# Fewer warm-up products, first gate released earlier, and a rearranged routing chain in an eight-core attention and expert kernel

**Trace summary.** The page is one execution under the profiler, slowest core; times in us unless marked ns, Lnnn a source line. Parts: engine busy times, 40 slices in busy tenths (PEclk is TensorE's granted clock), DMA queues, the critical chain, the costliest instruction groups (busy, mean ns, idle before and its releaser), DMA issues.

```text
span 68.3 us, 1457 instructions; the slowest of 8 cores (67.5 to 68.3 us)
## 1 busy us (share of the span) xinstructions
PE 63.1 (92%) x508; PEld 61.3 (90%) x508; DVE 43.0 (63%) x122; ACT 29.8 (44%) x61; POOL 38.8 (57%) x45
## 2 busy tenths in 40 slices
PE   3995999899999999999999999999999999999920
PEld 3994999799999999999989988999998999999910
DVE  1146899996644659668996666786999544340330
ACT  0706466692463276326834823475333335030110
POOL 5144361599535087989960998179406789808000
PEclk9999999999999999999999999999999999999999
DMA  0858999999988999999982000000000000000011
GB/s 0 170 113 229 259 332 292 288 349 298 158 101 253 290 333 353 328 337 355 345 315 102 5 0 0 0 0 0 10 0 0 5 0 10 0 0 0 0 38 38
DMA packets 5015, 9.74 MB, mean 143 GB/s; under 512 B 656, under 2 KB 2192, under 8 KB 5008
## 3 DMA queue, kind: packets, MB, share of 16 engines
q1 hardware_dynamic: 4720, 9.57, 47.2%
q10 hardware_dynamic: 288, 0.07, 0.5%
HBM read 9.51 MB, written 0.13 MB: 141 GB/s over the span
## 4 chain that ended last, share of the span: by engine, by line
PE 76%; DMA 8%; DVE 8%; issue 2%; SPq 2%; ACT 1%
PE psum L271 20%; PE psum L238 15%; PE psum L239 13%; PE psum L240 13%; PE psum L286 8%; DMA stage<-w_all 8%; DVE w_lo L185 2%; PE psum L334 2%; DVE lr L581 2%; PE psum L352 1%; PE psum L280 1%; PE psum L361 1%; PE psum L311 1%; SPq L216 1%; SPq L217 1%
## 5 line engine op out<-in xcount | busy, mean ns | idle before, releaser
L185 POOL TENSOR_TENSOR w_lo<-stage,w_hi 128x512 fp32r<-128x512 f32 (+1 forms) x21 | 26.0, 1253 | 14.6 <-ACT w_hi L415 14.5
L238 PE MATMUL psum<-x,w_hi 128*128 128x256 f32 x88 | 26.8, 304 | 0.6 <-POOL w_lo L185 0.4
L240 PE MATMUL psum<-x,w_lo 128*128 128x256 f32 x88 | 24.8, 282 | 0.0
L239 PE MATMUL psum<-x,w_hi 128*128 128x256 f32 x88 | 24.8, 282 | 0.0
L545 DVE TENSOR_TENSOR h<-s_buf,psum 128x512 f32<-128x512 f32 x22 | 15.0, 686 | 11.1 <-PE psum L240 9.9
L421 ACT ACTIVATE s_buf<-psum 128x512 f32<-128x512 f32 x22 | 13.1, 596 | 19.5 <-PE psum L240 19.5
L238 PEld LDWEIGHTS psum<-x,w_hi 128*128 128x128 f32 x88 | 16.7, 190 | 1.3 <-DVE x L615 0.5
L271 PE MATMUL psum<-stage,h 128*128 128x128 f32 x128 | 16.9, 275 | 0.0
L239 PEld LDWEIGHTS psum<-x,w_hi 128*128 128x128 f32 x88 | 16.8, 191 | 0.0
L240 PEld LDWEIGHTS psum<-x,w_lo 128*128 128x128 f32 x88 | 16.7, 190 | 0.0
L415 ACT CAST w_hi<-stage 128x512 fp32r<-128x512 f32 (+1 forms) x24 | 13.5, 581 | 6.9 <-DMA stage<-w_all 6.9
(11 more groups left out here) (106 smaller groups left out, 42.9 us busy)
## 6 DMA issues: line engine op xcount, KB each, us to landing
stage<-w_all SPq DMA_DIRECT2D x20, 384.0 KB, 14.9
stage<-w_all SPq DMA_DIRECT2D x2, 256.0 KB, 5.5
col_sb<-columns SPq DMA_DIRECT2D x1, 322.0 KB, 10.2
stage<-w_all SPq DMA_DIRECT2D x2, 128.0 KB, 4.2
x_sb<-x SPq DMA_DIRECT2D x1, 128.0 KB, 10.3
bqk_bc<-bias_row SPq DMA_DIRECT2D x1, 128.0 KB, 12.8
xT_sb<-xT SPq DMA_DIRECT2D x1, 128.0 KB, 14.5
outT<-yT SPq DMA_DIRECT2D x2, 64.0 KB, 1.6
```

The costliest lines, as they stand in the source:

```text
L185: eng.tensor_tensor(cut(w_lo, c % W_RING, piece), cut(stage, c, piece), cut(w_hi, c % W_RING, piece).bitcast(F32), ALU.subtract).then_inc( ...
L238: nc.tensor.matmul(dst, hi, pair[:, 0, :], start=True, stop=False)
L239: nc.tensor.matmul(dst, hi, pair[:, 1, :], start=False, stop=False)
L240: return nc.tensor.matmul(dst, lo, pair[:, 0, :], start=False, stop=True)
```

**Old kernel.**

- time, three runs: 70.74 us (70.5 to 71.21)
- profiled execution's own time: 70.04 us
- its span, slowest core (5): 68.3 us; cores 67.5 to 68.3
- PE busy: 63.1 us (92%)
- DVE / ACT / POOL busy: 43.0 / 29.8 / 38.8 us
- PE in slices 9 to 38 of the page's 40: 9 tenths or more in all
- chain that ended last: PE 76%, DMA 8%, DVE 8%
- granted TensorE clock: 1.0 on six cores, 0.996 and 0.999 on the others

**Computes.**

```python
xn = _layernorm(x, axis=-1)
s = _L0_attn_ref(xn, ...)          # its own layernorm, then attention over channels
# _L0_ffn_ref: 16 experts, 352 hidden units, each token weighed over its top 8
logits = x @ router_w.T
topk_vals, topk_idx = jax.lax.top_k(logits, TOP_K)
topk_w = jax.nn.softmax(topk_vals, axis=-1)
dense_w = zeros((T, E)).at[arange(T)[:, None], topk_idx].add(topk_w)
g = jnp.einsum('th,efh->etf', x, gate_w)
u = jnp.einsum('th,efh->etf', x, up_w)
h = jax.nn.silu(g) * u
out_e = jnp.einsum('etf,ehf->eth', h, down_w)
out = jnp.einsum('te,eth->th', dense_w, out_e)
...
g = _silu(_L0_ffn_ref(xn, ...))
x = x + s * g
```

**Patch.** Two of the ten warm-up products go, and the two between the transposes and the first gate as well. `gate(n)` waits for the high half of its weights alone; the waits for the low half of the tokens and of the weights move behind its first and second product. The router computes hi·hi and hi·lo as one product of 32 columns, so four products instead of six, and VectorE adds the two parts itself (a copy and an addition, then the top 8 from SBUF). GpSimd computes the reciprocal deviation of each chunk by itself. VectorE makes `w_lo` of pair 3 and multiplies pair 1 (`hidden(1)`) in the middle of the routing, before its second half.

```diff
-WARM_UP, WARM_MID, WARM_END = 10, 0, 2
+WARM_UP, WARM_MID, WARM_END = 8, 0, 0
...
             def split(dst, n, k):
                 w = n % W_RING
                 for b in range(2):
-                    last = product(dst[:, b * T:(b + 1) * T], w_hi[:, w, k, b, :], w_lo[:, w, k, b, :], x2)
+                    out, hi, lo = dst[:, b * T:(b + 1) * T], w_hi[:, w, k, b, :], w_lo[:, w, k, b, :]
+                    nc.tensor.matmul(out, hi, x2[:, 0, :], start=True, stop=False)
+                    if n == 0 and k == 0 and b == 0:
+                        pe.wait_ge(s_xlo, CH)
+                    nc.tensor.matmul(out, hi, x2[:, 1, :], start=False, stop=False)
+                    if k == 0 and b == 0:
+                        wait_lo(pe, n, 1)
+                    last = nc.tensor.matmul(out, lo, x2[:, 0, :], start=False, stop=True)
                 return last
...
                 if n == 0:
-                    pe.wait_ge(s_xlo, CH)
-                wait_lo(pe, n, 1)
+                    pe.wait_ge(s_xhi, CH)
+                pe.wait_ge(s_whi, hi_count(n) - len(pieces(n)) + 1)
...
                 for j in range(CH):
-                    last = product(misc[:, j * E:(j + 1) * E], x2[:, 0, half(j)], x2[:, 1, half(j)], rt2)
+                    parts = misc[:, 2 * j * E:2 * (j + 1) * E]
+                    nc.tensor.matmul(parts, x2[:, 0, half(j)], rt2.rearrange("p s e -> p (s e)"), start=True, stop=False)
+                    last = nc.tensor.matmul(parts[:, 0:E], x2[:, 1, half(j)], rt2[:, 0, :], start=False, stop=True)
...
-            rstd_of(0, CH)
+            for j in range(CH):
+                rstd_of(j, j + 1)
...
-                for j in range(CH):
-                    nc.vector.max(top8[:, j, :], logits[:, j, :])
-                step(nc.vector.tensor_copy(lg[:, :, :], logits))
-
-                nc.vector.scalar_tensor_tensor(out=ea[:, :, :], in0=logits, scalar=-1.0,
+                step(nc.vector.tensor_copy(lg[:, :, :], parts[:, :, 0, :]))
+                step(nc.vector.tensor_tensor(lg[:, :, :], lg[:, :, :], parts[:, :, 1, :], ALU.add))
+                for j in range(CH):
+                    last = nc.vector.max(top8[:, j, :], lg[:, j, :])
+                step(last)
+
+                nc.vector.scalar_tensor_tensor(out=ea[:, :, :], in0=lg[:, :, :], scalar=-1.0,
...
                 step(nc.vector.tensor_tensor(lr[:, :, :], lr[:, :, :], lg[:, :, :], ALU.not_equal))
+
                 hidden(0)
+                split_lo(dve, DVE_LO[1])
+                hidden(1)
                 dve.wait_ge(s_lexp, 1)
...
-            dve.wait_ge(s_rstd, 1)
             for j in range(CH):
+                dve.wait_ge(s_rstd, j + 1)
...
-            for c in range(AHEAD):
-                if not lo_on_pool(c):
-                    split_lo(dve, c)
+            split_lo(dve, DVE_LO[0])
             routing()
...
-                if n > 0:
+                if n > 1:
                     hidden(n)
-                for c in ahead(n):
-                    if not lo_on_pool(c):
-                        split_lo(dve, c)
```

More of the change, by code:

```diff
@@ L235, in _ @@
         def _(pe):
[L236 to L240, removed]
             def split(dst, n, k):
@@ L510, in _ @@
                     rstd_of(CH, LT)
-                    pool.wait_ge(s_rstd, 2)
+                    pool.wait_ge(s_rstd, CH + 1)
                     step(nc.gpsimd.tensor_tensor(r2[:, :], mv[:, :, 1], rstd[:, :], ALU.mult))
@@ L569, in routing @@
                 dve.wait_ge(s_logit, 1)
-                logits = misc[:, 0:CH * E].rearrange("p (j e) -> p j e", e=E)
+                parts = misc[:, 0:2 * CH * E].rearrange("p (j s e) -> p j s e", s=2, e=E)
+                step(nc.vector.tensor_copy(lg[:, :, :], parts[:, :, 0, :]))
+                step(nc.vector.tensor_tensor(lg[:, :, :], lg[:, :, :], parts[:, :, 1, :], ALU.add))
                 for j in range(CH):
-                    nc.vector.max(top8[:, j, :], logits[:, j, :])
-                step(nc.vector.tensor_copy(lg[:, :, :], logits))
-                nc.vector.scalar_tensor_tensor(out=ea[:, :, :], in0=logits, scalar=-1.0,
+                    last = nc.vector.max(top8[:, j, :], lg[:, j, :])
+                step(last)
+                nc.vector.scalar_tensor_tensor(out=ea[:, :, :], in0=lg[:, :, :], scalar=-1.0,
                                                in1=top8[:, :, 0:1].broadcast_to([P, CH, E]),
```

**Effect.** Change in run time: +2.4%.

The changed kernel takes 72.66 us (median of five, 72.09 to 73.05) against 70.97 us for the kernel before in the same runs: 1.024 times as long, interval 1.016 to 1.033. Ratios and their intervals compare executions in which neither half of the chip was disturbed, while medians count all of them, so a ratio can differ from that of the medians. The profiled execution took 73.05 us.

The account below looks back on a forecast made before the run. TensorE was taken to bound the kernel from first gate to last down product; about 1.5 us lost to the slow clock, less 0.8 to 1.1 won back, gave about 0.4 us later: 71.1 us, range 70.3 to 71.9.

Parts of the forecast that it names:

- TensorE bounds the kernel and the first microseconds go straight into the end.: TensorE, first gate (6.90 us) to last down product (near 65.3): first gate's start, router's length and wait before gate 3 move the end.
- Cores still at 1.2 GHz begin the experts there for up to 3 us more, about 1.5 us of work.: Start of the experts, shorter warm-up: cores like core 4 probably at 1.2 GHz up to 3 us more, costing about 1.5 us.
- The 0.4 us of the sum: Whole kernel, slowest core: about 0.4 us later, from 1.5 us of clock loss against 0.8 to 1.1 won back.
- The gains and the idle time win back 0.8 to 1.1 us.: On cores that begin the experts at 1.2 GHz: the change's gains and TensorE's idle time recover some 0.8 to 1.1 us.
- The stall before gate 3: TensorE's 0.28 us wait for VectorE's low half of pair 3, forecast to go because that half is made earlier.
- the 0.22 forecast: Router on TensorE: two products fewer, at starts 0.11 us apart, give 0.22 us.
- 0.1 to 0.4 us earlier in all: Whole kernel if the clock is as before: net of the gains and the held routing, 0.1 to 0.4 us earlier.
- The routing held by GpSimd: Routing's new subtraction may be held beside GpSimd's low half of pair 2: hidden(0) near 11.9 instead of 11.18, costing 0.5 us.
- The costly case: Shorter warm-up leaves cores like core 4 at 1.2 GHz up to 3 us into the experts; about 0.4 us later in sum.

**Why the prediction was wrong.**

**The main cause.** The kernel is slower because the shortened warm-up leaves TensorE at 1.2 GHz at the start of the experts, for up to 7 us. In the changed kernel three of eight cores did some 6 to 7 us of the experts at 256-column products 0.21 us apart instead of 0.12 and ended at 70.0 to 71.3 us; three more were slow for about half as long and ended at 68.6 to 69.1, while the two that kept 2.4 GHz ended at 67.8 and 68.0. The short warm-up alone in the kernel before took 72.49 us against 70.17, 3.3% more. It is shown by the opposite as well: with the short warm-up and no held operation in the routing's second half the time stayed 2.1% up; with the old warm-up and no held operation it was 0.996 of the kernel before. Behind the clock stands a second cost of nearly the same size, VectorE's small operations held beside GpSimd: with the old warm-up put back alone the kernel still took 71.43 us, 1.8% more.

**TensorE bounds the kernel and the first microseconds go straight into the end.** Right. The core that reached its first down product at 15.55 us ended at 71.3; one that reached it at 12.30 ended at 68.0. Of these 3.3 us, 1.4 are a later first gate (7.63 against 6.23 us), since that core's input landed late in that execution; the rest came behind it.

**"Cores still at 1.2 GHz begin the experts there for up to 3 us more, about 1.5 us of work."** This step failed, in its size and in part in its mechanism. The size: core 3 read a granted clock of 0.50 from 8 to 14 us, with TensorE busy all the time, and core 7 went at 0.21 us per product from its first gate at 6.40 to about 13 us. With the short warm-up alone in the kernel before, the stretch from the first gate to the first down product took 7.8 to 8.3 us on the cores that were slow longest, against 5.05 to 5.25: 2.6 to 3.1 us lost rather than 1.5. I had taken for granted that a fully busy TensorE gets its clock back soon. The profile before already spoke against it: on one of its cores TensorE was busy with warm-up products and transposes without a pause from 1.05 to 6.9 us, all at the lower clock. The mechanism: in the profiled execution only core 7 had never been at 2.4 GHz before its first gate. Cores 0, 2, 3, 4 and 6 had reached it during or just behind the warm-up and dropped back between 7.6 and 8.9 us; core 0 read 0.91 from 7 to 8 us, then 0.50 up to 14. That a core at 2.4 GHz can lose it again was no part of the forecast. The 0.4 us of the sum were too small besides: 1.5 us less the 0.8 to 1.1 won back is 0.4 to 0.7.

**"The gains and the idle time win back 0.8 to 1.1 us."** In part. The stall before gate 3 went. The router itself fell from 0.59 to 0.47 us on core 5, but it now starts 0.24 us behind the gate's last product instead of 0.12, so from that product to the next expert product it took 0.71 us in both kernels, and the 0.22 forecast did not come on this core. For a full clock the forecast was 0.1 to 0.4 us earlier in all. The two cores with a full clock ended at 67.8 and 68.0 us, where the cores of before ended at 67.5 to 68.3; with the old warm-up and no held operation the kernel took 0.996 of the time before (0.992 to 1.001). Both allow such a gain, neither shows it. The power by chunk brought nothing: two single columns took 1.09 us together where the pair had taken 0.71, so counted from the start of the power the first normalised chunk began 0.15 us sooner, and the second was ready 0.13 us later.

**The routing held by GpSimd.** I forecast one hold, of the new subtraction: it took 1.25 us on core 5 instead of 0.19, and TensorE waited 0.51 us for hidden(0). Foreseen. Not foreseen was the second half of the routing. Before, it ran from 11.10 to 12.65 us on core 5 and was through 0.05 us before GpSimd began a run of three w_lo operations. With the longer first half, the low half of pair 3 and hidden(1) ahead of it, and the old warm-up put back, it starts at 12.4 to 13.1 us and runs into that run, where an operation of 32 elements with two SBUF inputs took 0.76 to 1.30 us. This cost TensorE one wait of 1.2 to 1.6 us on cores 1, 5, 6 and 7 and the kernel 1.8% (71.43 against 70.17 us); with one-input operations in their place the loss was gone (70.49 against 70.73 us). The Trainium skill, page "SBUF — State Buffer", section "SBUF: two separate sides", says that a VectorE operation with two SBUF inputs and a GpSimd operation that reads SBUF take one port pair as an exclusive lock, the first for its whole length. The trace agrees: the held ones ended with GpSimd's, the one-input ones took 0.35 us beside it.

**Why the two costs do not add.** With the clock's loss alone (held operations replaced) the kernel took 1.021 of the time before, with the holds alone (old warm-up) 1.018, with both 1.024, with neither 0.996; the intervals of the first three overlap. In the profile of the changed kernel TensorE has no wait for hidden(n) on any of the cores that ran at 1.2 GHz: they reach up(4) so late that hidden(2) is there. The two cores at full clock had no wait for hidden(2) either, only the 0.5 to 0.6 us for hidden(0): on core 5 two operations were held instead of three, and hidden(2) began at 15.75 us, where with the old warm-up back it began at 16.99. So how much the holds cost varies from run to run, but curing the clock alone uncovered them. It stays open how much of the difference between 1.033 (short warm-up in the kernel before) and 1.024 is the change's own gains; the two were not measured side by side (the kernel before took 70.17 and 70.97 us beside them), and which cores are slow varies from run to run.

**The range.** 70.3 to 71.9 us missed 72.66. The costly case was given one length for its slow stretch, 3 us. Stretches of that length do occur: with eight warm-up products and the two ahead of the gate, three cores stayed at 1.2 GHz until 2.8 to 3.8 us behind their first gate. But a kernel waits for its slowest core, and in every profile with the short warm-up that was one with about 7 us.

**What to carry to other kernels.**

Products that keep TensorE's clock up look free in a profile whose cores all run at full speed; before removing any, look at the spacing of the records on every core, and price the worst stretch at the low rate, not the mildest. Where VectorE does a chain of small operations with two SBUF inputs, its cost depends on where GpSimd's operations lie: 0.19 us or over 1 us each, so shifting the chain by 1.5 us, out of a gap that it had left with 0.05 to 0.54 us to spare, can cost more than the shift gains. When a change is slower for one shown reason, put that reason back alone: here it recovered little (1.018 after 1.024), and that uncovered the second.

**What was not expected of the hardware.**

- TensorE stayed at 1.2 GHz for 6 to 7 us although it was busy without a gap (core 3: 3.00 of 3.00 us busy, clock 0.50, twice in a row), while core 2 of the same execution was slow only from about 8.2 to 11.6 us (granted clock 0.60 from 8 to 9, 0.50 to 11, 0.69 from 11 to 12). What decides between the two was not found. The longest idle time of TensorE between the warm-up and the first gate does not decide whether a core falls at all: it was 0.35 us on core 2, which fell, and 0.36 on cores 1 and 5, which did not.
- A core can run at 1.2 GHz where the mean granted clock of its span reads 1.000, when its first clock record comes late: core 7 of the changed kernel, and core 1 of the kernel before with the short warm-up, which ended at 70.8 us.
- On core 6 with eight warm-up products and the two ahead of the gate, one wait of 2.00 us among the experts, until 18.11 us, was followed by a granted clock of 0.50 from 18.4 to 21.8 us.
- GpSimd's power of one column took about 0.55 us where two columns together took 0.71.
